# Transfers of 125 token rows issued as one of 112 rows and one of 13 rows

## What was changed

A helper issues each transfer twice, for partitions 0 to 111 and 112 to 124, and each half adds 16 to the semaphore that the whole added 16 to; what waits for it waits for twice the value. It is used for the input, the rows of gain and bias, XN, XR, the K and V tiles that `phase_attend` loads, the residual in `phase_out`, the tokens that go to XL, and the output. Transfers over 128 partitions, the indirect ones and the stores to KS and VS stay as they are.

```diff
+PA = 112
...
+        def in_parts(sp, to, of, sem):
+
+            for at in (slice(0, PA), slice(PA, P)):
+                sp.dma_start(to[at], of[at]).then_inc(sem, 16)
...
-                            sp.dma_start(tok[:, t, :], load[t * P:(t + 1) * P, :]).then_inc(s_in[t % 2], 16)
+                            in_parts(sp, tok[:, t, :], load[t * P:(t + 1) * P, :], s_in[t % 2])
...
-                                sp.dma_start(store[(t - 2) * P:(t - 1) * P, :], y[:, i]).then_inc(s_st[i], 16)
+                                in_parts(sp, store[(t - 2) * P:(t - 1) * P, :], y[:, i], s_st[i])
...
-                            sp.dma_start(rv[:, :, (c - 2) * CW:(c - 1) * CW], xch[c % 2]).then_inc(s_st[c % 2], 16)
-                            sp.wait_ge(s_st[c % 2], 16 * (c // 2))
+                            in_parts(sp, rv[:, :, (c - 2) * CW:(c - 1) * CW], xch[c % 2], s_st[c % 2])
+                            sp.wait_ge(s_st[c % 2], 32 * (c // 2))
...
-                        sp.dma_start(kt[t % 3], KS[t * P:(t + 1) * P, :]).then_inc(s_kk[t % 3], 16)
-                        sp.dma_start(vt[t % 3][:, :, 0:128], VS[t * P:(t + 1) * P, :].rearrange("p (k n) -> p k n", k=KD)
-                                     ).then_inc(s_vv[t % 3], 16)
+                        in_parts(sp, kt[t % 3], KS[t * P:(t + 1) * P, :], s_kk[t % 3])
+                        in_parts(sp, vt[t % 3][:, :, 0:128], VS[t * P:(t + 1) * P, :].rearrange("p (k n) -> p k n", k=KD),
+                                 s_vv[t % 3])
...
-                        sp.dma_start(tokC[:, :, c * CW:(c + 1) * CW], rv[:, :, c * CW:(c + 1) * CW]).then_inc(s_r[c], 16)
+                        in_parts(sp, tokC[:, :, c * CW:(c + 1) * CW], rv[:, :, c * CW:(c + 1) * CW], s_r[c])
...
-                            sp.dma_start(ptile(dram)[:, :, c * 512:(c + 1) * 512],
-                                         tokC[:, :, c * 512:(c + 1) * 512]).then_inc(s_st, 16)
-                        sp.wait_ge(s_st, 32)
+                            in_parts(sp, ptile(dram)[:, :, c * 512:(c + 1) * 512],
+                                     tokC[:, :, c * 512:(c + 1) * 512], s_st)
+                        sp.wait_ge(s_st, 64)
```

More of the change, by code:

```diff
@@ L405, in _ @@
                         for i in range(2):
-                            sp.dma_start(rows[:, i], row_bc(gain[i], D)).then_inc(s_row, 16)
+                            in_parts(sp, rows[:, i], row_bc(gain[i], D), s_row)
                     if load is not None:
@@ L416, in _ @@
                             if store is not None:
-                                sp.dma_start(store[(t - 2) * P:(t - 1) * P, :], y[:, i]).then_inc(s_st[i], 16)
+                                in_parts(sp, store[(t - 2) * P:(t - 1) * P, :], y[:, i], s_st[i])
                             if store_src is not None:
-                                sp.dma_start(store_src[(t - 2) * P:(t - 1) * P, :],
-                                             tok[:, t - 2]).then_inc(s_st[i], 16)
+                                in_parts(sp, store_src[(t - 2) * P:(t - 1) * P, :], tok[:, t - 2], s_st[i])
                         if t < NT and add is not None:
-                            sp.dma_start(ain[:, i], add[t * P:(t + 1) * P, :]).then_inc(s_ad[i], 16)
+                            in_parts(sp, ain[:, i], add[t * P:(t + 1) * P, :], s_ad[i])
                     load_slots(sp, took[0] + 2)
@@ L425, in _ @@
                         for i in range(2):
-                            sp.wait_ge(s_st[i], 16 * NT // 2 + (16 if store is not None else 0))
+                            sp.wait_ge(s_st[i], 32 * NT // 2 + (32 if store is not None else 0))
                 if mix:
@@ L462, in stats_of @@
                             if load is not None:
-                                dve.wait_ge(s_in[i], tt * 16 + 16)
+                                dve.wait_ge(s_in[i], tt * 32 + 32)
                             for h in range(2):
@@ L488, in _ @@
                     if gain is not None:
-                        dve.wait_ge(s_row, 32)
+                        dve.wait_ge(s_row, 64)
                     dve.wait_ge(s_sd, 1)
@@ L500, in _ @@
                             if store is not None:
-                                dve.wait_ge(s_st[i], tt * 16 + 16)
+                                dve.wait_ge(s_st[i], tt * 32 + 32)
                             if copy_kept:
@@ L517, in _ @@
                             if add is not None:
-                                dve.wait_ge(s_ad[i], tt * 16 + 16)
+                                dve.wait_ge(s_ad[i], tt * 32 + 32)
                                 st.link(nc.vector.tensor_tensor(to(), y[:, i], ain[:, i], ALU.add))
@@ L536, in _ @@
                         for i in range(2):
-                            act.sem_inc(s_st[i], 16)
+                            act.sem_inc(s_st[i], 32)
                     if copy_kept:
@@ L762, in _ @@
                             sp.wait_ge(s_ch, c)
-                            sp.dma_start(rv[:, :, (c - 2) * CW:(c - 1) * CW], xch[c % 2]).then_inc(s_st[c % 2], 16)
-                            sp.wait_ge(s_st[c % 2], 16 * (c // 2))
+                            in_parts(sp, rv[:, :, (c - 2) * CW:(c - 1) * CW], xch[c % 2], s_st[c % 2])
+                            sp.wait_ge(s_st[c % 2], 32 * (c // 2))
                         if c < NC:
-                            sp.dma_start(xch[c % 2], xv[:, :, c * CW:(c + 1) * CW]).then_inc(s_x[c % 2], 16)
+                            in_parts(sp, xch[c % 2], xv[:, :, c * CW:(c + 1) * CW], s_x[c % 2])
                 @block.tensor
@@ L802, in _ @@
                                                                    op0=ALU.add, op1=ALU.max))
-                            dve.wait_ge(s_x[c], cc * 16 + 16)
+                            dve.wait_ge(s_x[c], cc * 32 + 32)
                             xc = xch[c].rearrange("p t n -> p (t n)")
@@ L884, in _ @@
                     if normed:
-                        sp.dma_start(rows[:, 0], row_bc(A["L0_mix_bk"], D)).then_inc(s_row, 16)
-                        sp.dma_start(rows[:, 1], row_bc(A["L0_mix_bv"], D)).then_inc(s_row, 16)
+                        in_parts(sp, rows[:, 0], row_bc(A["L0_mix_bk"], D), s_row)
+                        in_parts(sp, rows[:, 1], row_bc(A["L0_mix_bv"], D), s_row)
                     if True:
@@ L1143, in _ @@
                     for t in range(NT):
-                        pe.wait_ge(s_kk[t % 3], 16 * (t // 3 + 1))
-                        pe.wait_ge(s_vv[t % 3], 16 * (t // 3 + 1))
+                        pe.wait_ge(s_kk[t % 3], 32 * (t // 3 + 1))
+                        pe.wait_ge(s_vv[t % 3], 32 * (t // 3 + 1))
                         if t == 0:
@@ L1285, in _ @@
                     for c in range(NC):
-                        dve.wait_ge(s_r[c], 16)
+                        dve.wait_ge(s_r[c], 32)
                         for t in range(NT):
@@ L1854, in _ @@
                     sp.dma_start(XL[N:NW * WD, :], pad).then_inc(s_st, 16)
-                    sp.dma_start(ptile(XL[0:N, :]), xlt.rearrange("p t h n -> p t (h n)")).then_inc(s_st, 16)
+                    in_parts(sp, ptile(XL[0:N, :]), xlt.rearrange("p t h n -> p t (h n)"), s_st)
                     load_slots(sp, s0 + 4)
-                    sp.wait_ge(s_st, 32)
+                    sp.wait_ge(s_st, 48)
                 @block.vector
```

## What the kernel has to compute

```python
edge_index = jnp.stack([src, dst])
xn = _layernorm(x, axis=-1)
x = x + _L0_gnn_ref(xn, L0_gnn_W, L0_gnn_a, src, dst) + _L0_mix_ref(xn[None], ...)[0]
x = x + _L0_ffn_ref(_layernorm(x, axis=-1)[None], ...)[0]
xn = _layernorm(x, axis=-1)
x = x + _L1_gnn_ref(xn, edge_index, ...) + _L1_mix_ref(xn[None], ...)[0]
x = x + _L1_ffn_ref(_layernorm(x, axis=-1)[None], ...)[0]
return x
```

## Where the time went without the edit

| | before |
|---|---|
| median of three runs, us | 3980.82 |
| the profiled execution's own time, us | 3991.59 |
| its span, us | 3989.8 |
| mean granted TensorE clock | 0.879 |
| PE busy | 3027.5 us (76%) |
| PEld busy | 2461.4 us (62%) |
| DVE busy | 1832.1 us (46%) |
| ACT busy | 821.6 us (21%) |
| POOL busy | 486.2 us (12%) |
| moved by DMA | 287.22 MB, mean 72 GB/s |
| SyncE's direct transfers (queue q1) | 194.41 MB, 15.6% of 16 DMA engines' span |

### Profiler output for the unedited kernel

How to read it: one execution, slowest core, us unless ns; L and a number is a source line. 1 busy time by engine, 2 the same in 40 slices (tenths; PEclk the granted TensorE clock), 3 DMA queues, 4 the chain that set the end, 5 groups by cost and what they waited for, 6 DMA issues and landing times. The chain is left out here.

```text
span 3989.8 us, 52649 instructions
## 1 busy us (share of the span) xinstructions
PE 3027.5 (76%) x16042; PEld 2461.4 (62%) x16043; DVE 1832.1 (46%) x2900; ACT 821.6 (21%) x1573; POOL 486.2 (12%) x470
## 2 busy tenths in 40 slices
PE   1789889879998959068993538888888887479676
PEld 0675548778887936055672427777777776339545
DVE  3039881134455343823223346666565665023433
ACT  0110101132222021011220123333343343011110
POOL 0000000000000000001112034444343331000000
PEclk9999999989998969557997669999999999589878
DMA  2100001111112201133854143333232322312001
GB/s 97 53 32 0 0 0 52 45 39 45 35 45 102 71 10 42 62 116 122 293 197 133 55 85 96 83 96 84 73 90 71 78 73 67 127 32 79 16 27 57
DMA packets 209743, 287.22 MB, mean 72 GB/s; under 512 B 43094, under 2 KB 169795, under 8 KB 208777
## 3 DMA queue, kind: packets, MB, share of 16 engines
q1 hardware_dynamic: 150182, 194.41, 15.6%
q0 software_dynamic: 54320, 71.87, 6.9%
q10 hardware_dynamic: 5040, 18.35, 1.1%
HBM read 218.33 MB, written 64.60 MB: 71 GB/s over the span
## 5 line engine op out<-in xcount | busy, mean ns | idle before, releaser
L2128 POOL DMA_INDIRECT bigB<-XL,edge_ix x320 | 407.1, 1272 | 146.2 <-issue 73.1
L565 PE MATMUL banks<-ident,stage 125*128 125x125 f32 x400 | 88.5, 398 | 377.1 <-DVEq L527 372.1
L565 PEld LDWEIGHTS banks<-ident,stage 125*128 125x128 f32 x400 | 71.7, 210 | 394.2 <-issue 378.6
L575 PE MATMUL banks<-stage_r,featA_r 128*125 128x256 f32 x960 | 272.1, 283 | 21.6 <-DVE bigB_r L1282 13.1
L1675 POOL DMA_INDIRECT featA<-XN,tok_i x35 | 33.0, 943 | 2046.4 <-POOLq L1458 1804.3
L2168 PE MATMUL banks<-bigB,bigC 125*128 x960 | 240.5, 393 | 49.1 <-ACT bigC L2253 29.5
L575 PE MATMUL banks<-stage_r,bigB_r 128*125 128x256 f32 x960 | 272.2, 284 | 0.0
L729 PE MATMUL banks<-stage 125*125 125x500 f16 (+1 forms) x1176 | 235.8, 351 | 14.1 <-DVE stage L688 9.0
L575 PE MATMUL banks<-ring_r,featA_r 128*125 128x256 f32 (+1 forms) x800 | 246.6, 308 | 0.0
L2168 PEld LDWEIGHTS banks<-bigB,bigC 125*128 125x128 f32 x960 | 178.9, 190 | 93.5 <-issue 64.3
L729 PEld LDWEIGHTS banks<-stage 125*125 125x125 f16 x1176 | 148.0, 139 | 102.5 <-DVE stage L688 47.6
(11 more groups left out here) (396 smaller groups left out, 6493.7 us busy)
## 6 DMA issues: line engine op xcount, KB each, us to landing
bigC<-in_L_ffn_W SPq DMA_DIRECT2D x32, 1024.0 KB, 10.7
YS<-featA ACTq DMA_DIRECT2D x35, 512.0 KB, 4.6
XN<-stage SPq DMA_DIRECT2D x20, 500.0 KB
bigC<-DR SPq DMA_DIRECT2D x80, 125.0 KB, 3.3
ring<-in_L_mix_W_qkv SPq DMA_DIRECT2D x8, 1024.0 KB, 8.2
bigB<-XL,edge_ix POOLq DMA_INDIRECT x320, 4.0
bigC<-in_x SPq DMA_DIRECT2D x10, 500.0 KB
stage<-in_x SPq DMA_DIRECT2D x4, 1250.0 KB
```

The lines of the kernel that those rows point to most:

```text
L565: m = nc.tensor.transpose(bank[2 * i + k // 4][:, (k % 4) * P:(k % 4 + 1) * P], y[:, i, k * 128:(k + 1) * 128], ident[0:P, 0:P])
L575: m = nc.tensor.matmul(out_, a, b, start=(i == 0), stop=(i == len(todo) - 1))
L2128: nc.gpsimd.indirect_dma_start(out=xg[:, (k * 4 + g) * XW:(k * 4 + g + 1) * XW], out_offset=None, in_=XL, in_offset=bass.IndirectOffsetOnA ...
```

## Measured

New time over old: 0.9612, so faster.

With the change the kernel takes 3840.7 us (median of four runs, 3816.01 to 3863.69) against 3981.61 us before (median of four runs too). The ratio is 0.9612, with a 95% interval of 0.9565 to 0.966: it is 3.9% faster.

What follows compares the result with a forecast made beforehand. The prediction took TensorE to bound the kernel for most of its span, with faster transfers paying only where a 125-row transfer ends the wait. Its terms summed to about 126 us off 3981 us, so 3855 us, range 3800 to 3945 us.

Steps and rivals of the forecast that it cites:

- That 125 rows go to about five engines, 112 to all sixteen, and that the 13 rows cost little: In the split transfers: the assumed dealing of rows to DMA engines, on which the savings rest; no time of its own.
- The input load: Loading the input tiles: of 42.1 us of waits for in_x, about 20 us saved, with latency and statistics staying.
- The stores of the normalized tiles to XN: Storing normalized tiles: of 52.9 us of waits for the store to XN, about 35 us saved.
- The K and V tiles: Attention's K and V loads: of 61.1 us of waits inside a 110 us stretch, about 45 us saved.
- The final store: The last store, 22 us with nothing else running: about 11 us saved.
- The ends of the other stores: Ends of stores that a phase waits out: about 15 us saved, given as an estimate.
- The projection's weight slots: The projection's 56.2 us wait for its second weight slot: shrinks, but TensorE is busy then, so nothing counted.
- The rival: In each split transfer: 13 rows go to one engine, no transfer gets faster, about 4000 us; no separate chance given.

## Review

### Why the prediction was right, and which of its terms was too small

The main cause of the measured 3.9% is that a transfer of 125 rows is carried by five DMA engines, and that 112 rows go to sixteen and 13 rows to thirteen. The number that shows it is the count of 4-byte packets with which each engine that takes part closes its share: 2280 more for 95 more issues, 24 each, which is 16 + 13 - 5. In the input load five packets moved at once before, and sixteen were the number that stood longest after (31.3 of 50 us, and 4.3 of 32 us). With both issues kept at 125 rows and the columns halved instead, each further issue added 5 packets and the time did not change (ratio 1.0026, 0.999 to 1.0061); with 63 and 62 rows it added 6, for nine engines and two, and the kernel took 4202.4 us, 5.2% more than before. So it is not that there are two issues; it is what the number of rows divides by, in all nine numbers of rows that were run.

The prediction was 3855 us, with 3800 to 3945 us as its range; the kernel took 3840.7 us. Step by step:

- That 125 rows go to about five engines, 112 to all sixteen, and that the 13 rows cost little: right. It was read from a rate of 86 GB/s and a DMA share of 0.23 in a stretch in which nothing else moved, beside 288 GB/s for a load of 3750 KB. (Those are KB of 1024 bytes, so in 13.0 us it is 295 GB/s; nothing hangs on it.)
- The input load, 20 us: right. Its waits went from 42.1 to 21.5 us, 20.6.
- The stores of the normalized tiles to XN, 35 us: right. The waits for them went from 52.9 to 9.2 us, 43.7 less, but 6.0 us of that came back as waits for TensorE (4.2 to 10.2 us). VectorE's idle time at that line fell by 37.7 us, and the two loops together became 37.6 us shorter.
- The K and V tiles, 45 us: the stretch, from the phase's first instruction to the first use of its sums, went from 110.9 to 66.4 us, 44.5 less, so the size was right. In the profiled run of the change 33 of these us were lost again behind it, since the matmuls that follow ran 101 us at a mean clock of 0.62 in place of 68 us at 0.97. The prediction had no such term. A second profile of the same kernel has those matmuls at 67 us and 0.96, and a kernel that keeps 125 rows in every transfer has them at 101 us and 0.62. So this stretch is at either level in different executions, with the change and without it.
- The final store, 11 us: right. The wait went from 21.3 to 9.9 us, 11.4.
- The ends of the other stores, 15 us: this term was mis-sized, by half. Phases ended with waits of 17.3 us (a store to XR), 15.5 us (to XN, two phases together) and 11.9 us (to XR), and these became 2.8, 4.8 and 5.3 us: 31.8 us less. They stood in the waits of SyncE's own queue, from which they could have been added up ahead.
- The projection's weight slots, a wait that shrinks and brings nothing: nothing is right, but it hardly shrank, from 56.2 to 55.4 us. ScalarE waited there while TensorE had work.
- The rival, that the 13 rows all go to one engine and the time is about 4000 us: it fell. With one engine for them each issue would have added 16 + 1 - 5 = 12 packets, and it added 24. It was also priced too high. 13 rows are about half of the 25 that one engine had before, not as many, so that even then an engine would have had 7 + 13 = 20 rows, fewer than 25. That danger is real for other numbers of rows, as the kernel with 63 and 62 rows shows.

The forecast sum was 126 us. The terms as measured are 20.6 + 37.7 + 44.5 + 11.4 + 31.8 = 146.0 us; less the 33 us of the slower clock that is 113 us of the 127.8 us between the two profiles. The other 15 us had no term in the sum and were not traced one by one; 6 of them lie in the phase behind the stores to XR, which ends with the store to XL and went from 96 to 90 us. Between profiles with that stretch at the higher clock (spans 3989.8 and 3828.3 us) the gain is 161.5 us. So the forecast of 3855 us was near the median of 3840.7 us in part by luck: one term was too small by 17 us and about 15 us had no term, while some runs of the change were at the lower clock, for which the sum had no term either.

### What to carry to other kernels

Before blaming bandwidth for a slow transfer, look at the DMA share and GB/s of a stretch in which it is alone: here a share of 0.23 with transfers queued went with five packets at once. Choose the number of rows of each issue for its divisors, and add up the rows that one engine gets over all parts, since the parts followed one another here (nine packets at once, then two, with 63 and 62 rows): 112 + 13 gave 8 and 65 + 60 gave 9, but 63 + 62 gave 38 and lost 5.2%. To check it, divide the growth in packets under 512 bytes by the number of added issues.

### What the runs showed of the hardware that was not expected

- Splitting 125 rows nearly in the middle is a gain of 3.5% at 65 and 60 rows and a loss of 5.2% at 63 and 62.
- Two transfers in flight on one queue did not use more engines than one: with two tiles of 125 rows queued, five packets moved at once for 31.3 of 50 us and six for 3.7 us. The two parts of a tile follow one another as well (with 63 and 62 rows eleven packets or more moved at once for 0.2 us of 50), and the split by columns gained nothing (ratio 1.0026); splitting 125 rows pays only because the parts reach more engines than the whole.
- With sixteen engines at a share of 0.99, loads of K tiles in packets of 4096 bytes, of V tiles in packets of 512 bytes and of the queries in packets of 1664 and 1672 bytes together moved 233 GB/s. In the input load a 4096-byte packet moved at 23.4 GB/s on five engines (27 to 77 us, before) and at 18.1 GB/s on sixteen and thirteen (25 to 57 us, with the change), by the packets' bytes over their times; more engines gave more in all, but not in proportion.
- In the matmuls behind the loads of K and V tiles, TensorE's granted clock fell from 1.00 to 0.50 at 3395 us of the profile with the change, while PE was busy without a pause of note (20.55 of the 21 us from 3373 us on), and it stayed there until 3481 us. That costs 33 us a time (101 us for the stretch in place of 68), and it comes in some executions and not in others of one and the same kernel. With the change it fits the two groups of run times (3816 to 3830 and 3855 to 3864 us). Before there are two groups as well (3976 to 3991 and 4005 to 4016 us), but the mean clock does not part them, as runs of 3980.32 and 4013.14 us both had 0.872.
- In the clock records of all eight profiles the level goes with the moment at which the clock rose to 1.00, counted from the first of those matmuls. Where it rose 4 to 6 us after it (before, the second profile of the change, 65 and 60 rows) it held for 61.4 us, nearly to the end of the stretch. Where it rose between 2 us ahead of it and 3 us after it (the other five) it held for 20.5 to 23.9 us and was then at 0.50 for 85.3 us. Why the two go together was not tested.
